# A decoder layer on eight cores: products of zeros on TensorE taken out of its queue

## The chip, the cores and the metric

The kernel runs on all eight cores of one Trainium2 chip. Each core works on its own two sequences of the batch and nothing passes between cores. The time is the device time of the slowest core, in microseconds. A profile records one execution on all eight cores. The page is that of the slowest of them, here core 5. Engines are called PE (TensorE), DVE (VectorE), ACT (ScalarE), POOL (GpSimd) and SP (the queue that issues most transfers).

## What is computed

One layer with self-attention, cross-attention to an encoder output, and a mixture of eight experts, each with a residual and a layer norm:

```python
# D=128, H=16 heads of 8, S=256, SE=1601, FF=512, E=8 experts, 2 of them used for a token
def _attn(q_in, k_in, v_in, ...):
    Q, Kp, V = q_in @ wq + bq, k_in @ wk + bk, v_in @ wv + bv      # cut into heads
    scores = jnp.einsum('bqhd,bkhd->bhqk', Q, Kp) / jnp.sqrt(HD)   # causal mask in self-attention
    a = jax.nn.softmax(scores, axis=-1)
    return jnp.einsum('bhqk,bkhd->bqhd', a, V).reshape(...) @ wo + bo

x = _layernorm(x + _attn(x, x, x, ..., True), ln1_g, ln1_b)
x = _layernorm(x + _attn(x, encoder_output, encoder_output, ..., False), ln2_g, ln2_b)
x = _layernorm(x + _moe(x, ...), ln3_g, ln3_b)      # softmax router, best two experts, gelu between two products
```

## The kernel before

Each core has B = 2 sequences of 256 tokens, with 1601 encoder positions each. All work is cut into operations (a projection, one tile of scores, one exponential, one partial sum with the values, one expert), and one long string, `ORDER` (L206), gives their order. Every letter stands for a stream of operations (`streams`, L171), and `make_plan` (L219) takes the next operation of a stream at each letter. Each engine then walks the same `PLAN` and issues its share of each operation. An engine's own queue is thus in a fixed order written out by hand, and semaphores alone join the engines.

The beginning on PE is this. `qk` of the first sequence makes keys and queries from `xT[0]` and the weights `wc`, in full float32. It waits for the transfers of `xT[0]` (semaphore `xt_in_sem`) and of the first weights (`w_first`). ACT and DVE cut the results into three bfloat16 parts (`qk_part`). `keys4` and `queries4` spread these parts over rows by 48 products with the selector `sel`, two copies of 24. Then come `v` of the first sequence, the first projections of the encoder output (`val`, `k`, from `ctx_t`), and the first maxima. After that PE comes to `qk` of the second sequence, which waits for the transfer of `xT[1]`, and to its selector products (`rows_k`, `rows_q`, 24 at a time). The transfers of `load_ctx(0)` stand ahead of that of `xT[1]` in SP's queue (L597 to L602), and SP waits for no engine there.

Products of zeros stand at two kinds of places. A tensor `zeros`, 128 x 512 in bfloat16, is set by DVE as its first instruction (L1103). PE's queue begins with `FIRST_WARM` = 9 products of it, 512 columns each (L641 to L643), ahead of `qk`. The letter `z` of the plan stands at 14 more places and issues two products of 256 columns each (`warm`, L806 to L814). Their results go to unused columns of the bank `O_BANK`, or, inside an open accumulation of sums, are zeros added to it. In the order of the string: two z's before a tile of scores in the first cross-attention tiles, two more soon after, one far on among the sums of the second sequence, one and then two among the first experts, and the last six after PE's last product that has a use.

Of the kernel before, what the change touches and what calls it, by code (L numbers as in the profile page):

```python
# [21 lines left out]
F32 = mybir.dt.float32  # L22
BF16 = mybir.dt.bfloat16
# [6 lines left out]
ALL_B, S, D, H, SE, FF, E = 16, 256, 128, 16, 1601, 512, 8  # L30
B = ALL_B // CORES
HD = D // H
P = 128
# [12 lines left out]
VC = HD + 1  # L46
# [1 line left out]
SCALE = float(HD) ** -0.5  # L48
MASKED = -1e30
EPS = 1e-5  # L50
FIRST_WARM = 9
HALVES = ("scores0", "scores1")
HALVES_IN_TURN = ("scores1", "scores0")
BANK = 512
# [10 lines left out]
SLOT_BANKS, O_BANK = 2, 4  # L65
# [48 lines left out]
def last_unit(side, b, n):  # L114

    return max(u for u, (team, _) in enumerate(UNITS[side, b]) if team == n)


def ends_team(op):
    name, side, b, u = op  # L120
    return last_unit(side, b, UNITS[side, b][u][0]) == u
# [17 lines left out]
def routing(b):  # L139
    return ([("logit", "c", b, 0)] + [("route", "c", b, k) for k in range(ROUTE_STEPS)] + [("comb_t", "c", b, 0)])  # L140
# [6 lines left out]
def maxima(groups):  # L147

    for side, b, i in groups:
        g, first, _ = TEAMS[side, b][i]  # L150
        if side == "c":
            begin = half_maxima_of(b, g, TEAMS[side, b][i - 1]) if first else 0
            yield from (("half_max", side, b, 2 * KT * g + n)
                        for n in range(begin, half_maxima_of(b, g, TEAMS[side, b][i])))
        else:
            yield from (("max", side, b, 3 * (g // 2) + k) for k in ((1 + g % 2,) if g % 2 else (0, 1)))
        yield ("shift", side, b, i)
# [7 lines left out]
def rows_of_shift(side, b, g):  # L165

    twice = side == "s" or (b, g) == (B - 1, len(TEAMS[side, b]) - 1)
    return ("shift_rows2" if twice else "shift_rows", side, b, g)


def streams():  # L171


    groups = [(side, b, g) for side in "sc" for b in range(B) for g in range(len(TEAMS[side, b]))]
    tiles = [(side, b, u) for side in "sc" for b in range(B) for u in range(len(UNITS[side, b]))]
    return dict(
        a=[(name, "s", 0, 0) for name in ("qk", "keys4", "queries4")],
        b=[("qk", "s", 1, 0)],
        i=[("v", "s", b, 0) for b in range(B)],
        r=[(name, "s", 1, h) for h in range(HG // 2) for name in ("rows_k", "rows_q")],  # L180
        s=[("scores", *tile) for tile in tiles if tile[0] == "s"]
        + [(name, *tile) for tile in tiles if tile[0] == "c" for name in HALVES_IN_TURN],
        m=list(maxima(groups)),
        t=[rows_of_shift(*group) for group in groups],
        x=[("exp", *tile) for tile in tiles],
        y=[("o_copy", *group) for group in groups],
        u=[("sums", *tile) for tile in tiles],
        z=[("warm", "z", 0, n) for n in range(WARM)],
        k=[("k", "c", b, n) for b in range(B) for n in range(NSL)],
        v=[("val", "c", b, n) for b in range(B) for n in range(NSL)],  # L190
        d=[("st_k", "c", 0, n) for n in range(NSL)] + [("ld_k", "c", 0, g) for g in range(HG)],
        e=[("st_k", "c", 1, n) for n in range(NSL)] + [("ld_k", "c", 1, g) for g in range(HG)],
        q=[("resid", "s", b, 0) for b in range(B)],
        p=[("prepare", "s", 0, 0)],
        **{str(b): chain("s", b) + [("q", "c", b, 0)] + [("rows_q", "c", b, h) for h in range(HG // 2)] for b in range(B)},
        **{str(2 + b): chain("c", b) + [("x2_split", "c", b, 0)] + routing(b) for b in range(B)},
        w=[("w_split", "e", 0, k) for k in range(2 * E)],
        c=[("comb_rows", "c", b, 0) for b in range(B)],
        h=experts(),
        j=[("expert_out", "e", b, e) for b in range(B) for e in range(E)],  # L200
        o=[(name, "e", b, 0) for b in range(B) for name in ("sum_t", "stat3", "rstd3", "apply3", "out")])


WARM = 14

ORDER = """  # L206
aaavmibikmmkrrmmrrmmmkktvdtmtssmmssuuxxxxtssmuuymxmymqxssmxxduumymuuyt000t00t00ssmxs00xvmks0yxuummmqvmmxmsxmmu
duytxxmmummssmmmksmummmuyxtmmmsssmmxyumssxxsmzz0mssmmmmuumxmdu11dmtexxmssssmmumkssmmuummxkdumssssmmyzzmxxumsss
smmummssxxmummx1mmssssm1xxummtummxxssmmussyxmmxxsxsuxmmssummussmssmummuup1mmssvssmssmme11uxuummxxssmmu1mssmmss
xmxutmssmuxxmssmmuummssssdyx1vvxxmmsseummuvmsssmmsuxx1msuxxmssxsmmxumummssssmmum1xssmumssmtumsmsuummmsxxsxuuym  # L210
sssexxxxxmmxsumssxmumsxmsumssmumssssmmdxuumxmssmussmmummssssxmmuutssmmuummwxxswsmuysxxsmmsxxsexuxmmssumssmmexe
eusmssswwmmumssmuumssmmxxuuxmmssssmmummss22xtuwwwm2ssmssmmuumssmmsusmmssummumssxwwxssxmmuummssmssmyuxxuxxxxxxm
ssmmuumxxmssssmmummmssu2twssm2uussxm2xmmwwsszummxssssuyuuss2mmmssxusxxxsmmxu2mmswssms2uumxxxss22tuussxxmssm2mu
xxxmwssussmmussuysmmmmsssuussus2suxx2xxsstussusswwcxxxussssyuxuss22uxssussc2222uuuxxx2y33h333h3hz3hhj33zz333hh
h3jhjh333hh33jj3hh3hjhhhj3hhjhhhhjjhjhhhjhhjhjjhooojooozzzzzzoooo
"""


# [6 lines left out]
PLAN = make_plan()  # L225
# [68 lines left out]
def decoder_layer(nc, a, out):  # L294
    with ExitStack() as ctx:  # L295
        def sb(name, shape, dt=F32):
            return ctx.enter_context(nc.sbuf_tensor(name, shape, dt))

        def sem(name):
            return ctx.enter_context(nc.semaphore(name))  # L300

        ps = ctx.enter_context(nc.psum_tensor("ps", [P, 8, BANK], F32))
# [14 lines left out]
        maskk = bf16_consts[:, 2:4, :]  # L317
        sel = sb("sel", [P, 2, 2, PARTS, P], BF16)
        half = sb("half", [P, 1])
        zeros = sb("zeros", [P, BANK], BF16)  # L320
        negone = sb("negone", [P, 1])
        one = sb("one", [P, 1])
        eps = sb("eps", [P, 1])
# [92 lines left out]
        read_out = [sem(f"read_out{n}") for n in range(BANKS)]  # L416

        last4_full, last4_out = sem("last4_full"), sem("last4_out")
        zeros_made, o_zeroed = sem("zeros_made"), sem("o_zeroed")
        part0, part1, parts_made = sem("part0"), sem("part1"), sem("parts_made")  # L420
        k_rest, pool_part1, pool_parts = sem("k_rest"), sem("pool_part1"), sem("pool_parts")

        scored, exped, summed, o_copied = sem("scored"), sem("exped"), sem("summed"), sem("o_copied")
# [20 lines left out]
        def at_least(eng, s, n):  # L444
            if n > 0:
                eng.wait_ge(s, n)
# [71 lines left out]
        def moe_no(b, e):  # L518
            return b * E + e
# [29 lines left out]
        def summed_up(op):  # L549

            return sum(ends_team(o) for o in PLAN[:PLAN.index(op)] if o[0] == "sums")

        def sums_open(op):

            before = [o for o in PLAN[:PLAN.index(op)] if o[0] == "sums"]
            return bool(before) and not ends_team(before[-1])

        block = ctx.enter_context(nc.Block())

        @block.sync  # L560
# [77 lines left out]
        def _(pe):  # L638
            pe = Queue(pe)
            mm, tr = pe.issues(nc.tensor.matmul), pe.issues(nc.tensor.transpose)  # L640
            pe.wait_ge(zeros_made, 1)  # L641
            for n in range(FIRST_WARM):
                mm(ps[:, O_BANK, :], zeros[:, 0:P], zeros[:], start=True, stop=True)  # L643

            def half_rows(hd):
                return slice(HROW * hd, HROW * (hd + 1))
# [154 lines left out]
            for op in PLAN:  # L801
                name, side, b, i = op
                if name != "max" and name in USES:
                    for j in range(USES[name]):
                        open_bank(pe, op, j)
                if name == "warm":  # L806
                    if ("queries4", "s", 0, 0) in PLAN[:PLAN.index(op)]:
                        pe.wait_ge(o_zeroed, 1)
                    at_least(pe, o_copied, summed_up(op))
                    for _ in range(2):  # L810
                        if sums_open(op):
                            mm(ps[0:VC, O_BANK, 0:S], zeros[:, 0:VC], zeros[:, 0:S], start=False, stop=False)
                        else:
                            mm(ps[:, O_BANK, S:2 * S], zeros[:, 0:P], zeros[:, 0:S], start=True, stop=True)  # L814
                elif name == "qk":
                    pe.wait_ge(xt_in_sem[b], 16)
                    pe.wait_ge(w_first, 16)
                    mm(bank(op, 0)[:, 0:S], w_sb[:, W["sa_wk"], :], xT[b][:], start=True, stop=True).then_inc(full(op, 0), 1)
# [73 lines left out]
                elif name == "proj":  # L892
                    wait_out(pe, ("o_t", side, b, 0))
                    w = W["sa_wo" if side == "s" else "ca_wo"]
                    for qt in range(QT):
                        last = mm(bank(op)[:, qt * D:(qt + 1) * D], o_t[side][:, qt * P:(qt + 1) * P], w_sb[:, w, :],
                                  start=True, stop=True)
# [7 lines left out]
                elif name == "logit":  # L905
# [3 lines left out]
                    for qt in range(QT):  # L909
                        last = mm(bank(op)[:, qt * E:(qt + 1) * E], x2t[b][:, qt * P:(qt + 1) * P], rw_sb[:],  # L910
                                  start=True, stop=True)
# [6 lines left out]
                elif name == "hidden":  # L918
                    n = SLOT[op[1:]]
# [13 lines left out]
                elif name == "expert_out":  # L933
                    n = moe_no(b, i)
# [162 lines left out]
        def _(dve):  # L1097
# [2 lines left out]
            stt, rmax, rsum_of = dve.issues(nc.vector.scalar_tensor_tensor), dve.issues(nc.vector.reduce_max), dve.issues(nc.vector.reduce_sum)  # L1100
            reduce, recip, memset = dve.issues(nc.vector.tensor_reduce), dve.issues(nc.vector.reciprocal), dve.issues(nc.vector.memset)
            bn_stats, bn_aggr = dve.issues(nc.vector.bn_stats), dve.issues(nc.vector.bn_aggr)
            memset(zeros[:].bitcast(F32), 0.0).then_inc(zeros_made, 1)  # L1103

            def set_up(b):

# [80 lines left out]
            for op in PLAN:  # L1187
                name, side, b, i = op
# [19 lines left out]
                elif name == "max" and side == "s":  # L1208
                    half, k = divmod(i, 3)
                    n = shift_no(side, b, 2 * half + max(k - 1, 0))  # L1210
# [6 lines left out]
                elif name == "half_max":  # L1217
                    u, hd = divmod(i, 2)
                    g, k = divmod(u, KT)
                    n = b * HG + g  # L1220
                    if k == 0 and hd == 0 and n >= 2:

                        before, of = divmod(n - 2, HG)
# [12 lines left out]
                elif name == "shift":  # L1236
                    n = shift_no(side, b, i)
# [328 lines left out]
```

## Time and profile before

| | before |
|---|---|
| median of 3 runs | 269.81 us (269.22 to 294.35) |
| profiled execution | 272.5 us |
| its span, slowest core (core 5) | 270.9 us |
| spans of the seven other cores | 266.7 to 267.3 us |
| around the slowest span | 272.5 - 270.9 = 1.6 us |
| PE busy on core 5 | 252.9 us, 93% |
| DVE, ACT, POOL busy on core 5 | 82%, 74%, 43% |

The span goes from the first to the last instruction of a core. A row of a timeline has the start in us, the time that the merged instructions took, the engine, the line, the operation, what it writes and reads, the shape and the count. Where the engine was idle before it, that time and what ended it stand in brackets. Nearly all instructions bear line L285, that of a helper, so they are told apart by their tiles. PEclk is the granted clock of TensorE as a share of 2.4 GHz: 1.00 is that level and 0.50 is 1.2 GHz. The column reads 1.00 also where no record of the clock exists yet, as in the first microseconds.

### The profile page before, as it was taken

Reading aid. Unit: us, or ns where it says so; the run is one execution under the profiler, and the core shown is the slowest. Engines: PE = TensorE matmul, PEld = TensorE weight load, DVE = VectorE, ACT = ScalarE, POOL = GpSimd, SP = SyncE. Lnnn points to the kernel's source line nnn. Section 1 sums busy time; section 2 is a strip of 40 time slices with the busy share of each in tenths; the row PEclk is TensorE's granted clock in tenths of the full one; section 3 lists DMA queues with packets and bytes.
Section 4 is the critical chain, followed back from the end, with each engine's and each line's share of the span. In section 5 each row is a group of like instructions: output and inputs, shape, how many; then the busy total and the mean of one; then the engine's idle time right before and its main releaser. Section 6 shows DMA issues by size and latency. Waiting matters only on the chain.

```text
span 270.9 us, 7067 instructions; the slowest of 8 cores (266.7 to 270.9 us)
## 1 busy us (share of the span) xinstructions
PE 252.9 (93%) x2747; PEld 146.5 (54%) x2747; DVE 221.4 (82%) x466; ACT 201.3 (74%) x312; POOL 116.9 (43%) x199
## 2 busy tenths in 40 slices
PE   6579998999999999999999999999999899999994
PEld 2455655543443434454334363344432799999993
DVE  2839856679899999988899988989877396897885
ACT  3427764576668697988999878889999677996840
POOL 8008614363306531301001878659885067321342
PEclk9979999999999999999999999999999999999999
DMA  6932341015411587500000222303110310004001
GB/s 131 319 119 58 94 93 36 2 40 111 111 41 44 113 165 160 124 0 2 4 0 2 78 80 80 97 22 100 59 40 4 117 43 0 2 0 157 2 0 42
DMA packets 12769, 18.24 MB, mean 67 GB/s; under 512 B 2992, under 2 KB 6976, under 8 KB 12736
## 3 DMA queue, kind: packets, MB, share of 16 engines
q1 hardware_dynamic: 12592, 17.63, 24.7%
q8 instruction: 22, 0.36, 0.6%
q10 hardware_dynamic: 144, 0.16, 0.3%
q14 instruction: 11, 0.09, 0.2%
HBM read 15.05 MB, written 2.74 MB: 66 GB/s over the span
## 4 chain that ended last, share of the span: by engine, by line
PE 70%; DVE 16%; ACT 5%; DMA 4%; issue 2%; SPq 1%; POOL 0%; POOLq 0%; DVEq 0%
PE ps L285 70%; DVE m_raw_c L285 12%; DMA xT<-in_xt 4%; ACT pt L285 3%; DVE mx L285 1%; SPq L595 1%; DVE h_lo L285 1%; DVE fin L285 0%; DVE o_tok_s L285 0%; ACT qx L285 0%; ACT x1t L285 0%; DVE bst_e L285 0%; DVE rsum_s L285 0%; DVE rest_k L285 0%; POOLq L295 0%
## 5 line engine op out<-in xcount | busy, mean ns | idle before, releaser
L285 DVE TENSOR_REDUCE m_raw_c<-ps 128x1 f32<-128x512 f32 (+1 forms) x208 | 124.3, 663 | 10.4 <-PE ps L285 9.7
L285 ACT ACTIVATE pt<-ps 128x1024 f32<-128x1024 f32 (+2 forms) x122 | 115.2, 982 | 17.2 <-PE ps L285 15.8
L285 PE MATMUL ps<-pt,vc 128*9 128x256 f32 (+1 forms) x832 | 61.1, 381 | 0.3 <-ACT pt L285 0.2
L285 PE MATMUL ps<-kx,qx 64*128 64x512 bf16 (+1 forms) x256 | 59.2, 335 | 2.1 <-DVE m_raw_c L285 0.8
L285 PE MATMUL ps<-qx,kx 64*128 64x256 bf16 (+1 forms) x416 | 47.7, 272 | 0.5 <-ACT pt L285 0.3
L285 PEld LDWEIGHTS ps<-kx,qx 64*128 64x128 bf16 x256 | 18.5, 93 | 35.7 <-DVE m_raw_c L285 14.7
L285 POOL TENSOR_TENSOR m_top<-mx,one 128x8 bf16<-128x8 f32 (+1 forms) x18 | 3.6, 201 | 68.3 <-DVE mx L285 68.2
L285 PEld LDWEIGHTS ps<-qx,kx 64*128 64x128 bf16 (+1 forms) x416 | 20.4, 95 | 18.0 <-ACT pt L285 8.8
L285 ACT ACTIVATE ht<-ps,wc 128x256 f32<-128x256 f32 x64 | 25.8, 472 | 2.7 <-PE ps L285 2.1
L285 PEld LDWEIGHTS ps<-pt,vc 128*9 128x9 f32 (+1 forms) x832 | 15.0, 89 | 22.9 <-issue 13.7
L285 DVE TENSOR_TENSOR h_lo<-ht,h_hi 128x512 fp32r<-128x512 f32 x32 | 23.6, 756 | 3.0 <-ACT h_hi L285 2.6
L285 POOL TENSOR_TENSOR w_lo<-stage,w_hi 128x512 fp32r<-128x512 f32 x16 | 20.4, 1274 | 1.3
L285 POOL TENSOR_TENSOR acc<-acc,scaled 128x256 f32<-128x256 f32 x12 | 10.7, 890 | 21.3 <-DVE scaled L285 21.1
L285 POOL TENSOR_TENSOR w_hi<-stage,one 128x512 fp32r<-128x512 f32 x16 | 16.6, 1038 | 6.2 <-PE ps L285 3.9
L285 PE MATMUL ps<-x_hi,w_lo 128*128 128x256 f32 x64 | 18.5, 289 | 0.0
L285 PE MATMUL ps<-h_hi,w_lo 128*128 128x256 f32 x64 | 18.3, 285 | 0.0
L285 ACT COPY qx<-ps 3x512 bf16<-3x512 bf16 (+1 forms) x27 | 13.9, 516 | 5.7 <-PE ps L285 5.5
L285 PE MATMUL ps<-h_lo,w_hi 128*128 128x256 f32 x64 | 18.1, 283 | 0.0
L285 PE MATMUL ps<-x_lo,w_hi 128*128 128x256 f32 x64 | 18.1, 283 | 0.0
L285 PE MATMUL ps<-x_hi,w_hi 128*128 128x256 f32 x64 | 18.1, 283 | 0.0
L285 PE MATMUL ps<-h_hi,w_hi 128*128 128x256 f32 x64 | 18.1, 283 | 0.0
L285 ACT CAST h_hi<-ht 128x512 fp32r<-128x512 f32 x21 | 13.0, 621 | 6.3 <-PE ps L285 5.3
(163 smaller groups left out, 410.2 us busy)
## 6 DMA issues: line engine op xcount, KB each, us to landing
stage<-in_w SPq DMA_DIRECT2D x16, 256.0 KB, 2.8
kx<-ck_scr SPq DMA_DIRECT2D x16, 150.1 KB
ck_scr<-k_part SPq DMA_DIRECT2D x18, 128.0 KB, 2.4
comb_rows<-comb_scr SPq DMA_DIRECT2D x8, 256.0 KB, 3.8
kx<-ck_scr SPq DMA_DIRECT2D x16, 100.1 KB
ctx_t<-in_ctx SPq DMA_DIRECT2D x6, 256.0 KB, 9.1
kx<-ck_scr SPq DMA_DIRECT2D x16, 50.0 KB
rows<-in_rows SPq DMA_DIRECT2D x1, 512.0 KB, 8.7
```

Source lines behind the costliest of these rows:

```text
L285: instruction = op(*args, **kwargs)
L595: sp.dma_start(ctx_t[b][:, k0:k0 + kn], a["ctx"][b, :, k0:k0 + kn]).then_inc(ctx_in_sem[b][n], 16)
```

## The change

The nine products at the beginning go, with PE's wait for `zeros_made`. The 14 letters `z` go out of the plan, and with them the 28 products of the branch `warm`. The tensor, its semaphore and DVE's memset go as well. The rest of `ORDER` is the same string, letter by letter, so every other operation stands in the same order on every engine.

```diff
-FIRST_WARM = 9
...
-        z=[("warm", "z", 0, n) for n in range(WARM)],
...
-WARM = 14
-
...
-        zeros = sb("zeros", [P, BANK], BF16)
...
-            pe.wait_ge(zeros_made, 1)
-            for n in range(FIRST_WARM):
-                mm(ps[:, O_BANK, :], zeros[:, 0:P], zeros[:], start=True, stop=True)
...
-                if name == "warm":
-                    if ("queries4", "s", 0, 0) in PLAN[:PLAN.index(op)]:
-                        pe.wait_ge(o_zeroed, 1)
-                    at_least(pe, o_copied, summed_up(op))
-                    for _ in range(2):
-                        if sums_open(op):
-                            mm(ps[0:VC, O_BANK, 0:S], zeros[:, 0:VC], zeros[:, 0:S], start=False, stop=False)
-                        else:
-                            mm(ps[:, O_BANK, S:2 * S], zeros[:, 0:P], zeros[:, 0:S], start=True, stop=True)
-                elif name == "qk":
+                if name == "qk":
...
-            memset(zeros[:].bitcast(F32), 0.0).then_inc(zeros_made, 1)
```

## Rows read from the trace of the kernel before

**Rows 1.** Spans of cores: us from first to last instruction, mean granted clock.

```profile
core 0: 267.3 us, clock 0.994
core 1: 266.7 us, clock 0.999
core 5: 270.9 us, clock 0.994
```

**Rows 2.** Chain that ended last, core 5: start us, us, what.

```profile
1.07 0.39 SPq L597
...
5.45 9.49 DMA xT<-in_xt
...
65.12 6.14 DVE m_raw_c L285 x10
...
215.79 5.48 PE ps L285 x44
```

**Rows 3.** Timeline of PE, core 5, first 27 us.

```profile
1.52 3.71 PE L285 MATMUL ps<-zeros 128*128 128x512 bf16 x9 [1.52 <-DVE zeros L285]
5.06 1.03 PE L285 MATMUL ps<-xT,wc 128*128 128x256 f32 x4
7.91 1.49 PE L285 MATMUL ps<-qk_part,sel 32*128 32x256 bf16 x48 [1.82 <-DVE qk_part L285]
...
14.98 2.07 PE L285 MATMUL ps<-xT,wc 128*128 128x256 f32 x4 [2.95 <-DMA xT<-in_xt]
...
20.84 1.48 PE L285 MATMUL ps<-qk_part,sel 32*128 32x256 bf16 x24
```

**Rows 4.** Timeline of PE, core 0, first 27 us.

```profile
5.32 1.10 PE L285 MATMUL ps<-xT,wc 128*128 128x256 f32 x4 [0.16 <-DMA xT<-in_xt]
8.25 2.74 PE L285 MATMUL ps<-qk_part,sel 32*128 32x256 bf16 x48 [1.82 <-DVE qk_part L285]
10.92 1.41 PE L285 MATMUL ps<-wc,ctx_t 128*128 128x128 f32 x8
...
17.22 1.48 PE L285 MATMUL ps<-qk_part,sel 32*128 32x256 bf16 x24
```

**Rows 5.** Timeline of PE, core 1, first 27 us.

```profile
5.33 1.64 PE L285 MATMUL ps<-xT,wc 128*128 128x256 f32 x4
8.79 1.49 PE L285 MATMUL ps<-qk_part,sel 32*128 32x256 bf16 x48 [1.82 <-DVE qk_part L285]
10.59 1.13 PE L285 MATMUL ps<-wc,ctx_t 128*128 128x128 f32 x8 [0.31 <-ACT ks L285]
...
16.61 1.48 PE L285 MATMUL ps<-qk_part,sel 32*128 32x256 bf16 x24
```

**Rows 6.** Timeline of PE, core 6, first 27 us.

```profile
5.34 1.91 PE L285 MATMUL ps<-xT,wc 128*128 128x256 f32 x4
9.07 1.49 PE L285 MATMUL ps<-qk_part,sel 32*128 32x256 bf16 x48 [1.82 <-DVE qk_part L285]
```

**Rows 7.** Stretches of core 5: us, busy us by engine (instructions), PEclk, DMA share, GB/s.

```profile
15.00:18.40 3.40, 3.40 (x9) 2.67 (x10) 1.28 (x4) 1.32 (x3) 0.00 (x0) 0.50 0.28 83
```

**Rows 8.** The same view of core 0.

```profile
8.00:11.00 3.00, 2.75 (x49) 1.75 (x49) 1.27 (x3) 0.69 (x1) 0.00 (x0) 0.51 1.05 300
```

**Rows 9.** Transfers issued by core 1 before 2 us: KB, us from issue to landing.

```profile
xT<-in_xt SPq DMA_DIRECT2D x1, 128.0 KB, 3.2
```

**Rows 10.** Timeline of PE, core 5, around two of the later places.

```profile
217.77 0.39 PE L285 MATMUL ps<-zeros 128*128 128x256 bf16 x2
...
221.09 0.60 PE L285 MATMUL ps<-zeros 128*128 128x256 bf16 x4
221.91 0.61 PE L285 MATMUL ps<-rw_sb,x2t 128*128 128x8 f32 x4 [0.22 <-ACT x2t L285]
```

**Rows 11.** Timeline of core 5 at the end: PE's last row, DVE's last row.

```profile
265.84 1.47 PE L285 MATMUL ps<-zeros 128*128 128x256 bf16 x12
...
268.05 0.61 DVE L285 SCALAR_TENSOR_TENSOR fin<-y_e,rstd_e,rows 128x128 f32<-128x128 f32 x2 [0.58 <-POOL rstd_e L285]
```

More of the change, by code:

```diff
@@ L201, in streams @@
         o=[(name, "e", b, 0) for b in range(B) for name in ("sum_t", "stat3", "rstd3", "apply3", "out")])
-WARM = 14
 ORDER = """
 aaavmibikmmkrrmmrrmmmkktvdtmtssmmssuuxxxxtssmuuymxmymqxssmxxduumymuuyt000t00t00ssmxs00xvmks0yxuummmqvmmxmsxmmu
[L208 to L215, printed above, removed]
+duytxxmmummssmmmksmummmuyxtmmmsssmmxyumssxxsm0mssmmmmuumxmdu11dmtexxmssssmmumkssmmuummxkdumssssmmymxxumssssmmu
+mmssxxmummx1mmssssm1xxummtummxxssmmussyxmmxxsxsuxmmssummussmssmummuup1mmssvssmssmme11uxuummxxssmmu1mssmmssxmxu
+tmssmuxxmssmmuummssssdyx1vvxxmmsseummuvmsssmmsuxx1msuxxmssxsmmxumummssssmmum1xssmumssmtumsmsuummmsxxsxuuymssse
+xxxxxmmxsumssxmumsxmsumssmumssssmmdxuumxmssmussmmummssssxmmuutssmmuummwxxswsmuysxxsmmsxxsexuxmmssumssmmexeeusm
+ssswwmmumssmuumssmmxxuuxmmssssmmummss22xtuwwwm2ssmssmmuumssmmsusmmssummumssxwwxssxmmuummssmssmyuxxuxxxxxxmssmm
+uumxxmssssmmummmssu2twssm2uussxm2xmmwwssummxssssuyuuss2mmmssxusxxxsmmxu2mmswssms2uumxxxss22tuussxxmssm2muxxxmw
+ssussmmussuysmmmmsssuussus2suxx2xxsstussusswwcxxxussssyuxuss22uxssussc2222uuuxxx2y33h333h3h3hhj33333hhh3jhjh33
+3hh33jj3hh3hjhhhj3hhjhhhhjjhjhhhjhhjhjjhooojooooooo
 """
@@ L418, in decoder_layer @@
         last4_full, last4_out = sem("last4_full"), sem("last4_out")
-        zeros_made, o_zeroed = sem("zeros_made"), sem("o_zeroed")
+        o_zeroed = sem("o_zeroed")
         part0, part1, parts_made = sem("part0"), sem("part1"), sem("parts_made")
@@ L551, in summed_up @@
             return sum(ends_team(o) for o in PLAN[:PLAN.index(op)] if o[0] == "sums")
-        def sums_open(op):
-            before = [o for o in PLAN[:PLAN.index(op)] if o[0] == "sums"]
-            return bool(before) and not ends_team(before[-1])
         block = ctx.enter_context(nc.Block())
```

## The prediction

> **What bounds the kernel now.** I read the cores' spans first, then the chain that ended last, then PE's timeline at the beginning on several cores, then the granted clock by stretches. The reader should see that the cores differ only in their first 20 us. Core 5 ended at 270.9, core 1 at 266.7, core 0 at 267.3 [rows 1]. A good mark on PE is the first block of 24 selector products of the second sequence. It starts at 16.61 on core 1, at 17.22 on core 0 and at 20.84 on core 5 [rows 3 to 5]. Core 0 is 0.61 behind core 1 at the mark and 0.6 at the end. Core 5 is 4.23 behind at the mark and 4.2 at the end. So a delay at the mark, from whatever cause, passes to the end one to one, and I price the beginning at that mark.
>
> Two things put core 5 behind. Its second `xT` landed late, 9.49 us after its issue, and PE stood idle for 2.95 us [rows 2, 3]. After that idle time the granted clock was 0.50 for 3.4 us, with PE busy all through [rows 7], where full clock would have done the same work in half the time: 1.7 us lost. Core 0 shows the smaller form. Its clock was 0.51 while the selector products ran, and these took 2.74 us where the other cores needed 1.49 [rows 4, 5, 8].
>
> After the mark the work passes between PE, DVE and ACT, and PE's rows take the largest part of the chain. In its middle there are two stretches of some 6 us that belong to DVE alone, one of them in [rows 2].
>
> **The nine products at the beginning.** They took 3.71 us, 0.41 us each for 512 columns [rows 3]. At the end of the kernel twelve with 256 columns took 1.47 us, 0.12 each, so 0.24 for 512 [rows 11]. The first nine therefore ran at about half clock, and they were all the work that PE had before `qk`. What they delay and what they bring must be priced apart.
>
> (a) The delay that goes. On core 1 `xT` landed 3.2 us after its issue. The issue stands at 1.07 on core 5, so I take 4.3 us. `qk` started at 5.33 [rows 2, 5, 9]. Up to 1.0 us comes free there. On core 0 `qk` waited for its transfer and started at 5.32 [rows 4]. Nothing comes free there. The start of `qk` after the change is 4.3 to 5.3.
>
> (b) `qk` at half clock. At full clock the selector products start 2.85 us after `qk` (5.06 to 7.91, core 5). At half clock they start 3.73 us after it (5.34 to 9.07 on core 6, whose four products took 1.91 against 1.03) [rows 3, 6]. After the change every core has the 3.73. Cost 0.9 against the best cores and nothing against core 6.
>
> (c) The 48 selector products at half clock. From their start to the next product is 2.67 us on core 0 (8.25 to 10.92) and 1.80 on core 1 (8.79 to 10.59) [rows 4, 5]. Cost 0.87. I take the half clock here on every core. `qk` keeps PE busy for only 2 us, and then PE waits 1.8 us for DVE's parts.
>
> (d) What follows is dense: 6.02 us at full clock from there to the mark (10.59 to 16.61) [rows 5]. Each us of it at half clock costs 0.5 us. How long does the clock stay down? In this trace the rise came about 3.2 to 3.4 us after dense work began in two cases (core 0's selector products, core 5's second `qk`) [rows 4, 7, 8]. On core 6 the clock was still at half at 7.25, 5.7 us after the zeros began. On core 5 it was up before 5.1, less than 3.6 us after [rows 3, 6]. So the bounds are 3.2 and 5.9 us from the first selector product. The time to the mark then grows by (3.2 - 2.67) / 2 = 0.3 at the least and by (5.9 - 2.67) / 2 = 1.6 at the most. The measured time is that of the slowest of eight cores, so I take a value near the upper end, 1.4.
>
> (e) Sum: `qk`'s start + 3.73 + 2.67 + 6.02 + (0.3 to 1.6). With a start of 4.3 to 5.3 the mark lies at 17.0 to 19.3. For the slowest core I take a start of 5.0 and 1.4, which gives 18.8. Core 1's 266.7 belongs to 16.61, so the slowest span becomes 266.7 + 2.2 = 268.9.
>
> The Trainium skill, "TensorE: Matmul & The Clock Gate", Part 1, says that the throttled clock is the default and activity releases it, and puts the penalty of the ramp below 1% of a typical kernel's span. As an estimate from that page this is at most 2.7 us here. The nine products' spacing agrees with the first half, and the sum in (e) stays under the second.
>
> A late second `xT` sets its own floor. On core 5 it was there at 14.98 and the mark followed 5.86 us later, of which 1.7 was the low clock [rows 3, 7]. After the change PE is still at work until 13 us or more, since (b) to (d) fill that idle time. I then expect no fall, and the mark at 20.84 - 1.7 = 19.1.
>
> The memset that goes was DVE's first instruction, and DVE's next work depends on `qk`. It is worth nothing.
>
> **The 28 later products.** The last twelve end at 267.3, behind them on PE there is nothing, and the end is set by DVE's row at 268.05 and the store of the result [rows 11]. Worth 0. Four at 70.4 and four at 84.2 lie inside the two stretches in which DVE's maxima alone form the chain (the first is 65.12 for 6.14) [rows 2]. Worth 0 there. If DVE were not the bound, they would give 8 x 0.12 = 1.0. The two narrow ones, nine columns of weights, stand at 182.8 among the sums: no row here tells who binds there, so 0 to 0.24, and I take 0. Two at 217.8 stand in a dense run of PE which is on the chain (215.79 for 5.48): 2 x 0.12, some 0.2 [rows 2, 10]. Four at 221.1 end before ACT delivers `x2t`, for which PE still waited 0.22 [rows 10]: 0, at most 0.5. Total 0.2, with bounds 0 and 16 x 0.12 = 1.9. I take 0.2, the one place that PE's own rows put on the chain. PE is dense around every one of these places, so I expect no fall of the clock there.
>
> **The sum.** Ordinary cores: 268.9 - 0.2 = 268.7, and with the 1.6 around the span 270.3. A core with a late transfer: 270.9 - 1.7 - 0.2 = 269.0, and 270.6 with the 1.6. The profiled execution took 272.5, 2.7 above the median of 269.81. By the 1.6 that median belongs to a slowest span of 268.2, which is a mark at about 18.1, between the ordinary cores here and core 5. Half a microsecond to one is lost against such a run. I predict 270.5.
>
> **Rivals.**
>
> *The zeros only stood in the way.* The start gained in (a) and an early rise in (d) pay for (b) and (c) on every core. For: core 0 had half clock over the selector products and ended only 0.6 behind core 1. Against: it needs an early rise on all eight cores at once. Mark of the slowest 17.6: 266.7 + 1.0 - 0.2 + 1.6 = 269.1.
>
> *The later products are worth their whole time.* DVE's and ACT's stretches shrink because PE feeds them sooner. Against: DVE has no gap in the 6 us stretches. 270.5 - 1.7 = 268.8.
>
> *The clock doesn't rise before the mark (the slower side).* The pause between `qk` and the selector products, and then PE's waits for ACT and DVE, keep it at half. Place: 8 to 23 us. Price: the 6.02 us become 12.0, so the mark is at 5.0 + 3.73 + 2.67 + 12.0 = 23.4, the span 266.7 + 6.8 - 0.2 = 273.3, and the time 274.9. It decides once the rise comes later than about 16 us, from where on each further us costs 0.5. For: the clock fell on core 0 at about 8 us, although PE had worked until 6.4. Against: that core's clock rose again after 3.2 us of just this work.
>
> *No effect beyond the transfers.* If the second `xT` comes late on some core in most runs, the beginning is hidden behind it: 270.6, as worked out above. It counts with my forecast.
>
> **How the numbers follow.** Forecast with the late transfer 0.55 (269.7 to 271.6), zeros in the way 0.2 (269.1), later products worth their time 0.07 (268.8), clock stays down 0.13 (272 to 275), anything else 0.05. The range runs from 268.9 to 272.2. It takes in the first rival's value and the first part of the slow one. A change of 2%, 5.4 us, is about what a measurement of this kernel can tell from no change. Faster by more would need 264.4, below every core's span here: 0.01. Slower by more needs 275.2, the far end of the slow rival: 0.04. Within 2%: 0.95.
>
> **What would show it.** In the changed kernel's trace: `qk` starts at 4.0 to 5.3 and takes about 1.9 on every core. The 48 selector products take 2.7 on nearly all. The granted clock rises between 11 and 15 us. The mark lies at 17 to 19.3, and each core's end moves with it. DVE's stretches after 65 and 83 us are as long as before, and PE's run from the second sequence's `proj` to the transpose of `xn` is 0.2 shorter. The prediction is wrong if selector products run at full clock without the nine, if the clock falls again after 20 us, or if ends don't follow the mark.

## The result, and the profile after

The changed kernel took 272.16 us (median of 4 runs, 271.76 to 272.68), beside 269.9 us for the kernel before on the same chip. The ratio is 1.0093 with a 95% interval of 1.006 to 1.0127: within 2%, but clearly on the slow side, 2.26 us. I had predicted 270.5 us, a loss of 0.7 against the median of 269.81. The time lies inside the range of 268.9 to 272.2. The loss is about three times what I gave. Now and then an execution runs in a slower state of the chip (294.35 us in the kernel before, 292.55 in one range below), and the ratios leave it out.

The page of the changed kernel, which answers to the table of before:

```profile
span 271.1 us, 6994 instructions; the slowest of 8 cores (267.9 to 271.1 us)
## 1 busy us (share of the span) xinstructions
PE 249.9 (92%) x2710; PEld 143.3 (53%) x2710; DVE 221.5 (82%) x465; ACT 201.2 (74%) x312; POOL 116.9 (43%) x199
...
PEclk9999999999599999999999999999999999999999
```

The last line is the granted clock of the slowest core in 40 slices of 6.8 us. The 5 in the eleventh slice, at 68 to 75 us, is new. The cores (span, mean granted clock), beside [rows 1]:

```profile
core 0: 267.9 us, clock 0.999
core 1: 271.1 us, clock 0.986
...
core 4: 269.5 us, clock 0.996
core 5: 269.0 us, clock 0.996
```

Three things are to be seen: the start, the fall near 70 us on core 1, and a longer last stretch. I take them in this order.

**The start.** PE's timeline on core 4, which answers to [rows 3 to 6] (start us, us, what, idle time before it and what ended it):

```profile
5.09 2.07 PE L281 MATMUL ps<-xT,wc 128*128 128x256 f32 x4 [5.09 <-DMA wc<-in_wc]
8.99 2.75 PE L281 MATMUL ps<-qk_part,sel 32*128 32x256 bf16 x48 [1.82 <-DVE qk_part L281]
11.67 2.08 PE L281 MATMUL ps<-wc,ctx_t 128*128 128x128 f32 x8
...
15.09 1.03 PE L281 MATMUL ps<-xT,wc 128*128 128x256 f32 x4
...
19.18 1.05 PE L281 MATMUL ps<-qk_part,sel 32*128 32x256 bf16 x16
```

`qk` takes 2.07 us instead of 1.03 [rows 3], the selector products 2.75 instead of 1.49, the next eight products 2.08 instead of 1.13 (core 1 in [rows 5]). That is half clock, and at 15.09 `qk` of the second sequence runs at full clock again. The mark, the first block of 24 selector products of the second sequence, stands at 19.18. Over the eight cores it lies at 17.22 to 19.18. Before it lay at 16.44 to 17.22 on seven cores, and at 20.84 on core 5, whose second `xT` was late [rows 3 to 5].

**Near 70 us.** Stretches of core 1: from and to, us, busy us (instructions) of PE, PE's weight load, DVE, ACT and POOL, granted clock, DMA share, GB/s.

```profile
65.00:69.00 4.00, 3.00 (x34) 1.51 (x36) 4.00 (x7) 3.13 (x5) 1.61 (x2) 1.00 0.19 55
69.00:73.00 4.00, 4.00 (x34) 1.25 (x28) 2.79 (x6) 1.57 (x4) 0.89 (x5) 0.50 0.74 133
73.00:75.80 2.80, 2.80 (x22) 1.07 (x15) 1.32 (x3) 0.82 (x1) 0.00 (x0) 0.50 0.42 97
76.00:82.00 6.00, 5.80 (x52) 2.20 (x49) 5.30 (x12) 4.41 (x7) 0.36 (x1) 1.00 0.00 0
```

The granted clock falls to 0.50 (1.2 GHz) at 69 us and is back at 1.00 (2.4 GHz) at 76. PE's timeline of the same core:

```profile
67.43 0.39 PE L281 MATMUL ps<-kx,qx 64*128 64x512 bf16 x1
68.62 1.14 PE L281 MATMUL ps<-cq_part,sel 32*128 32x256 bf16 x12 [0.81 <-DVE m_raw_c L281]
...
71.62 1.90 PE L281 MATMUL ps<-pt,vc 128*9 128x256 f32 x16
```

On core 4, whose clock stayed up, the two last groups took 0.83 and 1.05 us, although the rows ahead of them are alike: there too PE was busy for 2.99 of 4.00 us (66 to 70), with the same idle time of 0.81. Before 68.62 PE waited for the last of DVE's ten maxima (`m_raw_c`). The kernel before had two pairs of zeros in that wait. Its core 1 (PE's timeline, then a stretch with the columns as above):

```profile
66.23 0.61 PE L285 MATMUL ps<-zeros 128*128 128x256 bf16 x4
67.11 0.83 PE L285 MATMUL ps<-cq_part,sel 32*128 32x256 bf16 x12 [0.26 <-DVE m_raw_c L285]
```

```profile
64.00:68.00 4.00, 3.58 (x44) 1.69 (x39) 3.65 (x7) 3.33 (x5) 1.09 (x2) 1.00 0.28 80
```

The idle time in front of the selector products was 0.26 us there and is 0.81 us now. The chain that ended last on core 1 of the changed kernel shows what that costs:

```profile
62.44 6.14 DVE m_raw_c L281 x10
68.58 0.05 issue
68.62 7.41 PE ps L281 x49
...
76.05 0.27 DVE rsum_s L281
```

DVE's stretch has its old length, 6.14 [rows 2], and PE's stretch behind it is the one that has grown. The other seven cores end 250.3 to 250.7 us after their mark. Core 1 ends 252.9 after it (271.1 - 18.16). So the 6.8 us at half clock cost 2.4 us.

**The last stretch.** From the start of DVE's last row `fin` to the end of the span it was 2.79 to 3.07 us on the eight cores before, and is 3.60 to 3.88 now. On core 2 (span 268.7):

```profile
264.82 0.61 DVE L281 SCALAR_TENSOR_TENSOR fin<-y_e,rstd_e,rows 128x128 f32<-128x128 f32 x2 [0.58 <-POOL rstd_e L281]
```

Behind the start of that row every core takes some 0.8 us longer, where the change touches nothing.

**What was gained.** From the first product with `o_t_c` to the transposes of `xn_c` PE needed 5.08 us on core 5 before (215.79 to 220.87) and needs 4.86 now (213.20 to 218.06). From the mark to DVE's last `fin` the cores needed 247.18 to 247.31 us before. Now the seven whose clock stayed up need 246.72 to 246.86, some 0.45 less.

### The profile page after: what moved, and what is told of

Read it like the earlier page. It is cut to its first block, busy times and chain, and to the rows that moved or that the text cites. A ratio compares the mean times of both kernels' runs of the same rounds, so it can differ in the third digit from the quotient of the medians.

```text
span 271.1 us, 6994 instructions; the slowest of 8 cores (267.9 to 271.1 us)
## 1 busy us (share of the span) xinstructions
PE 249.9 (92%) x2710; PEld 143.3 (53%) x2710; DVE 221.5 (82%) x465; ACT 201.2 (74%) x312; POOL 116.9 (43%) x199
## 4 chain that ended last, share of the span: by engine, by line
PE 71%; DVE 15%; ACT 5%; DMA 3%; issue 2%; SPq 1%; POOL 0%; POOLq 0%; DVEq 0%
PE ps L281 71%; DVE m_raw_c L281 11%; DMA xT<-in_xt 3%; ACT pt L281 3%; DVE mx L281 1%; SPq L585 1%; DVE h_lo L281 1%; DVE o_tok_s L281 0%; ACT qx L281 0%; ACT x1t L281 0%; DVE qk_part L281 0%; DVE fin L281 0%; DVE bst_e L281 0%; DVE rsum_s L281 0%; DVE rest_q L281 0%
## 5 line engine op out<-in xcount | busy, mean ns | idle before, releaser
L281 PE MATMUL ps<-pt,vc 128*9 128x256 f32 (+1 forms) x832 | 62.2, 388 | 0.4 <-ACT pt L281 0.4
L281 PE MATMUL ps<-kx,qx 64*128 64x512 bf16 (+1 forms) x256 | 60.0, 340 | 1.8 <-DVE m_raw_c L281 0.7
```

The source lines that it names most:

```text
L281: instruction = op(*args, **kwargs)
```

## The experiments

Each kernel but the repetition of the changed one is the kernel before or the changed kernel with one edit. In the string `ORDER` a `z` is a pair of products of zeros. I give the median, the range and the count of runs, then the ratio to the kernel before on the same chip with its 95% interval. A fall is counted from each run's list of cores. A core whose mean clock over the whole span is 0.9935 or less has had a stretch at half clock in the middle, since the start alone leaves about 0.995 to 0.999. That is a threshold I chose, and a core near it can be put on the wrong side: by the same count the kernel before has 12 in 840 cores beside these experiments, and two cores of the last kernel below stand at 0.993 only because their selector products ran at half clock.

**The start alone, and the later products alone.** The two halves of the change.

```diff
-FIRST_WARM = 9
+FIRST_WARM = 0
```

> Only the nine products at the beginning are out; the 28 later ones stay. Theory A (two costs: the late rise of the clock at the start, and a fall of the clock near 69 us where four products used to fill a wait): the start is as in the changed kernel (qk at 4.1 to 5.1, selector products 2.75 us, mark at 17.2 to 19.2), no core's granted clock falls between 20 and 260 us, spans 267.0 to 269.4, time 270.8 to 271.2, ratio to before 1.003 to 1.005. Theory B (the start is the whole loss, the fall on core 1 was chance and comes without the nine alone too): the same time as the changed kernel, 272.2, with a core that falls in the middle.

Measured: 270.23 us (269.83 to 270.56, 10), ratio 1.0002 [0.9976, 1.0027], beside 269.92. The marks lie at 17.82 to 18.31, the spans at 267.9 to 268.4, and no core of 80 fell. By the medians the start costs some 0.3 us, less than I had expected. The interval of the ratio takes in no loss at all.

```diff
-...sxxsmzz0mss... ...ssmmyzzmxx... (and the other twelve z)
+...sxxsm0mss...   ...ssmmymxx...
```

> Only the 28 later products are out; the nine stay. Theory A: the start is as before (mark 16.6 to 17.2 where no transfer is late), and on one or more cores the granted clock falls to 0.5 near 66 to 70 us, which costs that core 1.5 to 3 us; the slowest core 268.5 to 270, time 270.2 to 271.5. Theory B: no core falls after 20 us beyond what the kernel before has, time 269.6 to 270, nothing gained or lost.

Measured: 271.1 us (270.23 to 271.9, 10), ratio 1.0024 [0.9995, 1.0052]. In 40 of 80 cores the clock fell. In the profile three cores fell. One that did, one that did not, and then the stretches of core 0 (columns as above):

```profile
core 0: 269.5 us, clock 0.992
core 1: 266.9 us, clock 0.998
```

```profile
20.00:70.60 50.60, 45.86 (x557) 24.63 (x555) 38.65 (x81) 34.30 (x60) 23.91 (x65) 1.00 0.28 67
70.70:74.10 3.40, 3.37 (x28) 0.78 (x28) 2.31 (x5) 1.06 (x2) 0.89 (x5) 0.50 0.75 167
74.20:260.00 185.80, 181.73 (x1982) 105.04 (x1975) 162.87 (x332) 156.63 (x235) 80.67 (x110) 1.00 0.21 55
```

There is one fall on this core, of 3.4 us, at the place of the first two pairs. Core 0 ends 251.2 us after its mark (269.5 - 18.34), the unfallen cores about 249.9: 1.3 us for 3.4 us at half clock. So the products that I had priced at nothing or 0.2 of a gain are the larger loss, though the interval of the whole ratio still touches 1.

**Which of the 28?** The changed kernel, with only the two pairs near 70 us put back.

```diff
-...yumssxxsm0mssmm...
+...yumssxxsmzz0mssmm...
```

> The changed kernel with one pair of letters put back, the four products at 70.4 (ahead of the cross-attention's selector products, where PE otherwise waits 0.81 us for DVE). 24 of the 28 and the nine stay out. Theory A: the time of the start-only kernel, 270.8 to 271.2, and no fall near 69 us on any core. Rival (the fall hangs on the activity of the whole stretch of 60 to 90 us, or on the pair at 84): falls still come, near 70 or near 84, time 272.

Measured: 270.06 us (269.72 to 270.52, 10), ratio 0.9993 [0.9969, 1.0017], no fall in 80. PE on core 1 and the clock of core 0:

```profile
67.19 0.61 PE L285 MATMUL ps<-zeros 128*128 128x256 bf16 x4
68.06 0.83 PE L285 MATMUL ps<-cq_part,sel 32*128 32x256 bf16 x12 [0.27 <-DVE m_raw_c L285]
```

```profile
20.00:260.00 240.00, 231.64 (x2574) 131.78 (x2571) 205.10 (x420) 192.47 (x297) 105.94 (x181) 1.00 0.24 59
```

Four products, half a microsecond of work in a wait, hold the clock of the whole kernel. From mark to last `fin` all eight need 246.91 to 247.01, some 0.25 less than the kernel before. The other 24 and the nine at the beginning can go together at no measurable loss.

**The last twelve alone** (the six `z` at the end of `ORDER` taken out of the kernel before).

> Only the last twelve products, behind PE's last useful one, are out. By the step that gave them nothing: ratio to before 1.000, within 0.2%, and the same distance between DVE's last fin and the end of the span. The rival, that they hold back the end of the program or keep something awake that the end needs: a change of 0.5 us or more in the stretch after 264 us.

Measured: 269.94 us (269.35 to 270.98, 10), ratio 1.0 [0.9976, 1.0024]. Worth nothing, as predicted.

**The changed kernel again**, on another chip and with more runs.

> The changed kernel once more, beside the three kernels of this group. If the falls of the clock near 70 us make up most of the loss, the time is again 271.7 to 272.7, and the profile shows one or more cores fall to 0.50 between 68 and 72 us, each of them 1.2 us (a fall of 3.4 us) or 2.9 us (6.8 us) behind the end that its mark gives. If the first time was chance: 270.2, as the start-only kernel.

Measured: 271.61 us (271.1 to 272.22, 10), ratio 1.005 [1.0029, 1.007], beside 270.05. In 44 of 80 cores the clock fell (the first time, in 14 of 32). In the profile four cores fell between 69.3 and 70.2 us, each for 3.4 us. The last stretch is 3.54 to 3.90 us on all eight. So the long last stretch belongs to the kernel and is no chance.

**How much work, and where.** One pair instead of two in front of the selector products, two pairs behind them, and two pairs at the other place, near 84 us.

```diff
-...xxsm0mssmm...
+...xxsmz0mssmm...
```

> The changed kernel with one letter z put back at 70 us: two products instead of four. Theory A (what counts is how much of PE's idle time ahead of the selector products is filled): the clock still falls on some cores, fewer than without any, 270.3 to 271.5. Rival (any product in the gap is enough, for it cuts the idle time in two): no falls, 270.1.

Measured: 270.71 us (270.0 to 272.11, 10), ratio 1.0017 [0.9995, 1.0039], 15 falls in 80. Half the work leaves a third of the falls.

```diff
-...xxsm0mssmm...
+...xxsm0zzmssmm...
```

> The changed kernel with the four products put back, but behind the selector products instead of ahead of them, so that the idle 0.81 us before these stays. Theory A (the gap itself must be filled): the clock falls as in the changed kernel, and the four products cost up to 0.4 us of PE besides: 271.5 to 272.7. Rival (the amount of work in the few us around 70 counts, wherever it is): few falls, 270.1 to 270.8.

Measured: 270.57 us (270.31 to 272.07, 10), ratio 1.0022 [1.0, 1.0043], 3 falls in 80. PE on core 1:

```profile
68.48 0.83 PE L285 MATMUL ps<-cq_part,sel 32*128 32x256 bf16 x12 [0.81 <-DVE m_raw_c L285]
69.24 0.61 PE L285 MATMUL ps<-zeros 128*128 128x256 bf16 x4
```

Here the idle time of 0.81 is as long as in the changed kernel, and yet the clock hardly falls. My theory for this run, that the gap itself has to be filled, fell. What holds the clock is that PE does somewhat more within these few microseconds, in the gap or just behind it. Behind the gap it isn't free, though: from mark to last `fin` this kernel needs 247.46 to 247.55 us, half a microsecond more than with the four products in the gap.

```diff
-...ssmmymxxum...
+...ssmmyzzmxxum...
```

> The changed kernel with the other pair put back, the four products at 84 us, and none at 70. Theory A: they are idle ballast, falls near 70 stay, the time is that of the changed kernel, 271.7 to 272.7. Rival (the clock follows the whole stretch up to 90 us): fewer or shorter falls, below 271.

Measured: 271.12 us (270.66 to 272.39, 10), ratio 1.0035 [1.0013, 1.0056], 44 falls in 80, at 70.1 to 71.1 us in the profile. The pairs at 84 us do nothing for the clock. This kernel and the one with the pairs near 70 us have the same parts left out except for the place of these four products: 271.12 against 270.06. They ran on two chips, where the kernel before took 270.05 and 269.92. So the falls cost the slowest core some 1 us: 1.06 by the two medians, 0.93 once each is taken against its own kernel before.

**What the nine are worth once nothing hides them.** The second `xT` is issued behind the first of the four context transfers instead of behind all four, with the nine and without.

```diff
-            load_ctx(0)
+            load_ctx(0, 0, 1)
             ...
+            load_ctx(0, 1, NSL)
```

Both keep the pairs at 70 us and leave out the other 24.

> The kernel before with the second xT's transfer moved ahead of three of the four slices of the first encoder output, the nine products and the pair at 70 kept, the other 24 products out. Question: did late transfers of the second xT hide what the nine are worth? If the second xT arrives by 10 us on every core, the mark is set by PE's dense run: 16.3 to 17.3 on all cores, none at 18, the slowest span 267.3, time 268.8 to 269.3, ratio to before 0.996. Rival: the slices of the encoder output, now later, take its place as a wait of PE, and the time stays at 269.9.

Measured: 268.44 us (267.86 to 268.64, 8), ratio 0.9936 [0.9913, 0.9959]. The marks lie at 15.98 to 16.89.

> The same with the nine products out. If late transfers hid their worth, then against the kernel with the nine it loses the cost that steps (a) to (d) of the prediction give without cover, 1.0 to 1.6 us: marks 17.0 to 19, time 270.1 to 270.5, the same as the kernel with the pair at 70 alone (270.06), since there PE and not the transfer sets the mark. If the nine are worth nothing by themselves: both the same.

Measured: 270.03 us (269.51 to 270.48, 12), ratio 0.9993 [0.9974, 1.0012], with marks at 17.28 to 18.43 and no fall in 96. PE on core 1 with the nine, then without:

```profile
5.33 1.88 PE L285 MATMUL ps<-xT,wc 128*128 128x256 f32 x4
9.04 1.49 PE L285 MATMUL ps<-qk_part,sel 32*128 32x256 bf16 x48 [1.82 <-DVE qk_part L285]
```

```profile
4.78 2.07 PE L285 MATMUL ps<-xT,wc 128*128 128x256 f32 x4 [4.78 <-DMA wc<-in_wc]
8.67 2.75 PE L285 MATMUL ps<-qk_part,sel 32*128 32x256 bf16 x48 [1.82 <-DVE qk_part L285]
```

The nine are worth 1.6 us (270.03 - 268.44), the shift of the marks. Without the nine the early transfer gains nothing: the ratio is 0.9993 here as with the pairs near 70 us alone. In the kernel before the late second transfer thus hides all but some 0.3 of what the nine are worth. That some core waits for it in most executions is my reading of the two pairs. The trace of the kernel before shows one such wait, of 2.95 us [rows 3]. Of the 1.4 us that the kernel with the nine gains over the kernel before, some 0.25 come from the 24 later products left out (mark to `fin` 246.93 to 246.96).

**A better start.** With the early transfer, seven products of zeros ahead and five in the pause between `qk` and the selector products.

```diff
-FIRST_WARM = 9
+FIRST_WARM = 7
+            for _ in range(5):   # behind qk of the first sequence
+                mm(ps[:, O_BANK, :], zeros[:, 0:P], zeros[:], start=True, stop=True)
```

> The same early transfer with the zeros placed where PE waits: seven products ahead of the first qk instead of nine (they end at 4.5 us, when the inputs land), and five more of 512 columns right behind it, in the 1.8 us wait for the three parts. If the half clock over the selector products and the delay of qk are what is left of the start: qk at 4.5 to 5.1, selector products 1.49 us on all cores, marks 15.9 to 16.9, time 268.3 to 268.9. Rival: the gap's products run past the wait and delay the selector products, or fewer ahead of qk make qk run at half clock on more cores: no better than with nine.

Measured: 268.07 us (267.63 to 269.2, 10), ratio 0.9929 [0.9907, 0.9951]. PE on core 0:

```profile
4.57 1.24 PE L285 MATMUL ps<-xT,wc 128*128 128x256 f32 x4
5.65 1.24 PE L285 MATMUL ps<-zeros 128*128 128x512 bf16 x5
7.69 1.49 PE L285 MATMUL ps<-qk_part,sel 32*128 32x256 bf16 x48 [0.80 <-DVE qk_part L285]
```

The fastest kernel here, 0.7% ahead of the kernel before. Against the one with nine ahead it is 0.4 us, and the intervals overlap. That step isn't settled. The gain over the kernel before is.

**The last stretch.** Nothing on PE's side explained it: all kernels above but the changed one keep the tensor of zeros and its memset, and their last stretch is 2.80 to 3.18 us, with or without the last twelve. What only the changed kernel lacks is DVE's memset. So I put one useless DVE instruction at the head of the changed kernel's DVE program, and, the other way round, moved the memset of the kernel before from DVE to POOL.

```diff
+            memset(held[:], 0.0)     # DVE, first instruction
```

> The changed kernel with one memset of a single column put at the head of DVE's program, where the memset of zeros stood. In both executions of the changed kernel, and in none of the eleven others, the stretch from DVE's last fin to the end of the span is 3.5 to 3.9 us on all eight cores instead of 2.8 to 3.1, and an 8 KB transfer of the instruction queue runs while the last store moves its data, instead of ahead of it. Theory: taking out one DVE instruction moved the place at which DVE's instructions are fetched, and one of the store's queues waits behind that fetch. Then this kernel's last stretch is 2.8 to 3.1 again on all cores and its time is 0.8 us below the changed kernel's 271.6: 270.8, the falls at 70 us staying. Rival (the tensor's removal, which moves all addresses, or the semaphore's): 3.5 to 3.9 stays, 271.6.

Measured: 271.17 us (270.74 to 271.71, 12), ratio 1.0018 [0.9993, 1.0042], 53 falls in 96. The last stretch is back at 2.82 to 3.15 us on all eight cores.

```diff
-            memset(zeros[:].bitcast(F32), 0.0).then_inc(zeros_made, 1)     # DVE
+            memset(zeros[:].bitcast(F32), 0.0).then_inc(zeros_made, 1)     # POOL
```

> The kernel before with its memset of zeros moved from DVE to POOL, all products of zeros kept. Same theory from the other side: DVE's program is one instruction shorter, as in the changed kernel, and the last stretch becomes 3.5 to 3.9 us on all cores, time 270.0 plus 0.8 = 270.7 (the nine start some 0.2 us later, behind POOL's slower memset). Rival: 2.8 to 3.1 stays, 270.0.

Measured: 270.61 us (270.06 to 292.55, 12), ratio 1.0002 [0.9976, 1.0029]. The last stretch is 3.50 to 4.04 us on all eight cores. The two ratios don't resolve 0.8 us, because late transfers of the kernel before were frequent on that chip (269.18 to 272.11). The last stretch, in sixteen cores out of sixteen, does. The DMA engines over the last 2.7 us of core 2 show what else moves. Each column is 1/40 of it, 67 ns: busy share in tenths, and GB/s. The changed kernel (266 to 268.7):

```profile
DMA  0000005899998300000010010000000000000000
GB/s 0 0 0 0 0 0 159 250 402 265 288 250 228 91 8 0 0 0 0 23 23 0 8 15 0 8 15 23 8 0 0 0 0 0 0 0 0 0 0 0
```

The same with the added memset (266.7 to 269.4):

```profile
DMA  0000000000000300000004899998510000000000
GB/s 0 0 0 0 0 0 0 0 0 0 0 0 0 121 0 0 0 0 0 0 0 99 258 296 311 258 311 243 144 23 0 0 0 0 0 0 0 0 0 0
```

The kernel before with its memset on POOL (265.7 to 268.4):

```profile
DMA  0000000000589999630000000000000000000000
GB/s 0 0 0 0 0 0 0 0 0 8 152 258 402 273 273 281 198 91 8 0 0 0 8 23 23 15 15 15 23 0 0 0 0 0 0 0 0 0 0 0
```

The single packet of 121 GB/s in the second pair is a fetch of instructions of 8 KB. It is over half a microsecond before the last store begins. In the first and third it falls into the store, as the spike of 402. Behind the body of the store a trickle of 8 to 23 GB/s then goes on until 0.7 to 0.9 us later. The store of 128 KB took 2.2 us from issue to landing in the changed kernel, 1.8 with the added memset and 1.9 before (core 4). That the trickle is the packets of the one queue that had to wait for the fetch is my reading of these lines. No run shows the queue by itself, nor which engine the fetched instructions belong to.

The same instruction also moves one wait of DVE, near 88 us and the other way. The kernel before, then the one with the memset on POOL (core 3 of both):

```profile
88.29 1.89 DVE L285 TENSOR_REDUCE m_raw_c<-ps 128x1 f32<-128x512 f32 x3 [0.46 <-PE ps L285]
```

```profile
89.08 2.50 DVE L285 TENSOR_REDUCE m_raw_c<-ps 128x1 f32<-128x512 f32 x4 [0.24 <-PE ps L285]
```

The idle time there is 0.23 to 0.24 us on all 24 cores in the profiles of the three kernels that lack DVE's memset (the changed kernel twice, and the one with the memset on POOL), and 0.46 to 0.48 on all 96 cores in the others, the changed kernel with the added memset among them. From mark to last `fin` the kernel with the memset on POOL, all its products of zeros kept, needs 246.95 to 247.01 us, 0.2 less than the kernel before. So the instruction costs 0.8 us at the end and gives 0.2 back on the way. Why that wait changes stays open.

## Why the prediction was half right

**The start, steps (a) to (e).** `qk` starts at 4.07 to 5.09 (predicted 4.3 to 5.3), the selector products 3.9 us after it (3.73), the next product 2.68 us after those (2.67), and the marks lie at 17.22 to 19.18 (17.0 to 19.3). The upper bound for the rise held: on core 4 the time from the next product to the mark is 7.51 us, 1.49 more than 6.02. The lower one was a little too high. On core 1 the clock was up soon after the selector products, and the eight products behind them took 0.10 more than the 1.13 of full clock, not 0.3:

```profile
10.78 1.23 PE L281 MATMUL ps<-wc,ctx_t 128*128 128x128 f32 x8
```

The Trainium skill's sentence cited there, from "TensorE: Matmul & The Clock Gate", Part 1, that the throttled clock is the default and activity releases it, agrees with this trace: without work in front, `qk` took 2.07 to 2.08 us on all eight cores, which is half clock.

**The setting against the median.** I said half a microsecond to one is lost against a run whose slowest core stands between ordinary and late. With the start alone changed the loss is 0.3 us by the medians, and its interval takes in no loss at all. What I had weighed as "No effect beyond the transfers" is true to that extent: the 1.6 us are there, as the pair with the early transfer shows, and the late transfer covers most of them.

**"Four at 70.4 ... Worth 0 there" and "PE is dense around every one of these places, so I expect no fall of the clock there".** This is the step that failed. The first half holds in itself: DVE's stretch is 6.14 as before, so the four products delayed nobody. The second half was false, and by a row that I could have read: inside this stretch of DVE, PE is the engine that waits. In the kernel before, PE of core 1 was busy for 3.58 of 4.00 us (64 to 68), and 0.61 of that was the zeros themselves. In the changed kernel it was busy for 3.00 of 4.00 (65 to 69). With the four zeros gone, the clock falls there in half of all cores: in the profiles 17 times for 3.4 us and once for 6.8. That costs 0.9 to 1.5 us on such a core, 2.4 for the long one, and some 1 us in the median of the slowest. I had put the fall of the clock only at the beginning, as the rival of the slower side, and gave it 0.13. I never asked for the idle time that the taken-out products themselves had covered. "The clock falls again after 20 us" stood among what would make the prediction wrong, and it did.

**"It is worth nothing" of the memset.** This step failed as well. As work it is worth nothing. As one instruction more in DVE's program it keeps a fetch of 8 KB out of the last store. Without it the last stretch takes 0.8 us more on each core, and the wait near 88 us gives 0.2 back. None of my terms could have held it.

**The other later products.** The last twelve are worth 0, as said. The four at 221.1 are worth 0: PE's wait for `x2t` grows from 0.22 [rows 10] to 0.66 us (core 5), so the work went and the wait took its place. The two at 217.8 give 0.22 (5.08 to 4.86), as predicted. The whole of them, 0.2 in the sum, measured 0.25: that is what the kernels with the memset gain between mark and last `fin`. The changed kernel gains 0.45 there, and the rest is the wait near 88 us that went with the memset. For the narrow pair at 182.8 hardly anything is left, as I took it, though no run took that pair out alone.

**The sum of it.** Start 0.3, falls 1.06, last stretch 0.8, the wait near 88 us -0.2, later products -0.25: 1.7 us. Measured were 1.6 (271.61 beside 270.05) and 2.3 (272.16 beside 269.9, four runs, among them the one with the fall of 6.8 us). Of the rivals, neither of the two faster ones came. The loss on the slow side came from another place and another cause than the one I had named.

## What to carry to other kernels

Before you take out work that computes nothing, look for the idle time that it covers, also where another engine is the bound: there PE waits, and a fall of its clock moves the bound to PE just behind. Price a warm-up by a kernel in which the transfer that hides it comes early. Here it is worth 1.6 us, and some 0.3 where it is hidden. And when every core's end moves with no engine's work changed, compare the traffic of the last two microseconds.

## What was not expected of the hardware

- Half a microsecond of small products at a wait of PE decides how often the granted clock falls to half for 3.4 us: 44 falls in 80 cores without them, 15 in 80 with half of them, none in 80 with all four in front of the selector products, and 3 in 80 with the four behind them and the gap left open. In one and the same execution some cores fall and others don't.
- A stretch of 3.4 us at half clock costs 0.9 to 1.5 us at the end, and one of 6.8 costs 2.4: less than half of the stretch. At full clock PE had waits there that the slower work fills: from 69 to 73 us it was busy for 3.11 of 4.00 us on core 4 of the changed kernel, and for all 4.00 on core 1 at half clock.
- One DVE instruction more or less, at the head of its program, moves a fetch of 8 KB of instructions into or out of the last store, and changes the last stretch of all eight cores by 0.8 us. It also changes one wait of DVE, some 180 us ahead of that store, by 0.2 us.
